# One-hots of the first edge loop kept in DRAM for the other three, and running sums scanned into PSUM

## The edit

Stage 1 still makes its one-hots on VectorE. ScalarE's queue now stores each of them, 128 x 896 bf16 (229 KB), to a DRAM tensor `hots`. In stages 2, 3 and 4 ScalarE's queue loads them from there into four buffers, which lie where `keys` was, and ScalarE casts them as before; the keys are no longer loaded in those stages. There are now 4 fp32r one-hot buffers in stages 2 to 4, apart from the PSUM buffers of the tiles, whose number stays. TensorE's columns go from 4 to 5.6 in stage 2 and from 3.6 to 4 in stage 4 on average; those of stages 1 and 3 stay. The running sums of stages 1, 2 and 3 and one more operand of stage 2 are written to PSUM where they went to SBUF, and transposed from there. In stage 2 the picks of tiles 4 and 5 stand at the end of the chunk.

```diff
@@ -52,9 +52,10 @@
 BIG = 1.0e30
 H0 = 14
 
-PE_COLS = ((7, 7, 7, 7, 8), (4,) * RING, (7, 7, 7, 7, 8), (4, 3, 4, 3, 4))
+PE_COLS = ((7, 7, 7, 7, 8), (6, 5, 6, 5, 6), (7, 7, 7, 7, 8), (4,) * RING)
 PE_MAX = max(max(c) for c in PE_COLS)
-BIT_BUFS = (3, 2, 3, 2)
+BIT_BUFS = (3, 4, 4, 4)
+LOOK = (3, 4, 4, 4)
 TILE_BUFS = (3, 2, 4, 2)
 TILE_BANKS = ((4, 5, 7), (4, 5), (2, 3, 4, 5), (4, 5))
 LN_EPS = 1.0e-5
@@ -134,6 +137,7 @@
         target = sb("target", [P, H1, 2], I16)
         one_hots = [sb(f"one_hot{b}", [P, H1, P], F32R) for b in range(max(TILE_BUFS))]
         bit_hots = [sb(f"bit_hot{b}", [P, H1, P], BF16)[:, :, :] for b in range(2)]
+        loaded_hots = [keys[:, b, 0:H1 * P].bitcast(BF16).rearrange("p (h n) -> p h n", n=P) for b in range(4)]
         work = sb("work", [P, 14, CH])
         (hT, qT, keep, qh, prod, u, d, Z, ph, O, mz_m, mz, nb, s_sb) = (work[:, k, :] for k in range(14))
         one_hot_lo = work[:, 5:7, :].rearrange("p a c -> p (a c)").bitcast(BF16).rearrange("p (j n) -> p j n", n=P)
@@ -259,7 +266,27 @@
             chunk = max(c for c in range(3 * RING) if first_tile(l, c) <= i)
             return chunk, i - first_tile(l, chunk)
 
-        one_hot_base = [tile_base[l] + sum(TILE_BUFS[0:l]) for l in range(LAYERS + 1)]
+        one_hot_base = [tile_base[l] + sum(LOOK[0:l]) for l in range(LAYERS + 1)]
+
+        def hots_of(l, t, i):
+
+            chunk, q = place(l, i)
+            c = bass.ds(chunk if t is None else t * RING + chunk, 1)
+            return hots[c, PE_MAX - PE_COLS[l][chunk % RING] + q, :, :].rearrange("o p n -> (o p) n")
+
+        def stores_of(t, i):
+
+            n = i // BIT_BUFS[0] + 1
+            return (n if t is None else t * (per_turn[0] // BIT_BUFS[0]) + n) * 16
+
+        def loads_before(l, b):
+
+            return sum(TURNS * per_turn[k] // 4 + (PE_COLS[k][0] + 7 + 3 - b) // 4 for k in range(1, l))
+
+        def loads_of(l, t, i):
+
+            n = loads_before(l, i % 4) + i // 4 + 1
+            return (n if t is None else t * (per_turn[l] // 4) + n) * 16
 
         def tile_no(base, l, t, i):
 
@@ -361,8 +386,9 @@
                             sp.wait_ge(bcast_ready, t * (RING * SH) + (r * SH + START))
                             sp.dma_start(shT[r], sh_split[c].rearrange("o k (g e) -> (o k g) e", e=CH)).then_inc(shT_loaded[r], 16)
 
-                        sp.wait_ge(one_hot_made, tile_no(one_hot_base, l, t, first_tile(l, max(r - 2, 0)) + START))
-                        load_keys(l, t, r + 2)
+                        if l == 0:
+                            sp.wait_ge(one_hot_made, tile_no(one_hot_base, l, t, first_tile(l, max(r - 2, 0)) + START))
+                            load_keys(l, t, r + 2)
                 for r in range(RING):
                     sp.wait_ge(outs_stored[r], 16 * (l + 1) * TURNS + START)
                 if l == 1:
@@ -457,24 +483,58 @@
 
             def cast_one_hot(l, t, i):
 
-                act.wait_ge(one_hot_made, tile_no(one_hot_base, l, t, i + 1 + START))
-                nc.scalar.activation(one_hots[i % TILE_BUFS[l]][:, :, :], bit_hots[i % BIT_BUFS[l]], ACT.Copy).then_inc(one_hot_cast, 1)
+                if l == 0:
+                    act.wait_ge(one_hot_made, tile_no(one_hot_base, l, t, i + 1 + START))
+                    nc.scalar.activation(one_hots[i % LOOK[l]][:, :, :], bit_hots[i % BIT_BUFS[l]], ACT.Copy).then_inc(one_hot_cast, 1)
+                    act.dma_start(hots_of(l, t, i), bit_hots[i % BIT_BUFS[l]].rearrange("p h n -> p (h n)"))\
+                        .then_inc(hot_stored[i % BIT_BUFS[l]], 16)
+                else:
+                    act.wait_ge(hot_loaded[i % 4], loads_of(l, t, i))
+                    if t is not None or i >= LOOK[l]:
+                        act.wait_ge(tile_ready, tile_no(tile_base, l, t, i + 1 - LOOK[l]))
+                    nc.scalar.activation(one_hots[i % LOOK[l]][:, :, :], loaded_hots[i % 4], ACT.Copy).then_inc(one_hot_cast, 1)
+                    if t is not None or i > 0:
+                        act.wait_ge(one_hot_cast, tile_no(one_hot_base, l, t, i))
+                        load_hot(l, t, i + 3)
+
+            def load_hot(l, t, i):
+
+                act.dma_start(loaded_hots[i % 4].rearrange("p h n -> p (h n)"), hots_of(l, t, i)).then_inc(hot_loaded[i % 4], 16)
+
+            def load_first(l):
+
+                if l == 1:
+                    for b in range(BIT_BUFS[0]):
+                        act.wait_ge(hot_stored[b], 16 * ((one_hot_base[1] + BIT_BUFS[0] - 1 - b) // BIT_BUFS[0]))
+                    act.wait_ge(one_hot_made, one_hot_base[1] + START)
+                else:
+                    for b in range(4):
+                        act.wait_ge(hot_loaded[b], 16 * loads_before(l, b))
+                    act.wait_ge(one_hot_cast, one_hot_base[l])
+                for i in range(4):
+                    load_hot(l, None, i)
 
             def cast_first(l):
 
-                for i in range(PE_COLS[l][0] + TILE_BUFS[l]):
+                if l > 0:
+                    act.wait_ge(parts_ready, PIECES * (l + 1))
+                for i in range(PE_COLS[l][0] + LOOK[l]):
                     cast_one_hot(l, None, i)
 
             def cast_next(l, t, r, which):
 
                 for i in tiles(l, r + 1, which):
-                    cast_one_hot(l, t, i + TILE_BUFS[l])
+                    cast_one_hot(l, t, i + LOOK[l])
 
             for q in range(PIECES):
                 std(q)
 
             act.wait_ge(zeros_ready, 1)
+            for c in range(NCH + 1, NCH + 3):
+                act.dma_start(hots[c].rearrange("k p n -> p k n"),
+                              qT.bitcast(BF16)[:, 0:H1 * P].unsqueeze(1).broadcast_to([P, PE_MAX, H1 * P])).then_inc(hots_zeroed, 16)
             cast_first(0)
+            act.wait_ge(hots_zeroed, 32)
             with act.Fori(0, TURNS) as t:
                 act.dma_start(q_edges[bass.ds(t * (RING * P * J), RING * P * J), :].rearrange("(p r a) f -> p r (a f)", p=P, r=RING),
                               qT.unsqueeze(1).broadcast_to([P, RING, CH])).then_inc(q_zeroed, 16)
@@ -484,6 +544,7 @@
                                   keep[0:P:D, :]).then_inc(keep_stored, 16)
                     cast_next(0, t, r, range(PE_MAX))
                     store(0, t, r, sums_chunks, CH)
+            load_first(1)
             for q in range(PIECES):
                 std(PIECES + q)
                 mix_copy(q, float(D) ** -0.5)
@@ -545,13 +609,13 @@
 
             def gather_tile(l, c, i, each=None):
 
-                b = i % TILE_BUFS[l]
+                b, hot = i % TILE_BUFS[l], i % LOOK[l]
                 pe.wait_ge(one_hot_cast, tile_at(one_hot_base, l, c, i + 1, each or PE_COLS[l][0]))
                 if c is not None or i >= TILE_BUFS[l]:
                     pe.wait_ge(tile_used, tile_at(tile_base, l, c, i + 1 - TILE_BUFS[l], each or PE_COLS[l][0]))
                 for h1 in range(H1):
                     for part in range(2):
-                        last = nc.tensor.matmul(banks[TILE_BANKS[l][b]][:, 0:H0 * D], one_hots[b][:, h1, :],
+                        last = nc.tensor.matmul(banks[TILE_BANKS[l][b]][:, 0:H0 * D], one_hots[hot][:, h1, :],
                                                 h_parts[:, part, h1 * H0 * D:(h1 + 1) * H0 * D],
                                                 start=(h1 == 0 and part == 0), stop=(h1 == H1 - 1 and part == 1))
                 last.then_inc(tile_ready, 1)
@@ -595,14 +654,17 @@
                 mix(q, bd_q)
 
             gather_first(1)
-            with pe.Fori(0, NCH) as c:
-                gather_next(1, c, range(2))
-                pe.wait_ge(prod_ready, c + 1)
-                pe.wait_ge(mz_ready, c + START)
-                for cols in SPANS:
-                    last = nc.tensor.matmul(acc_wide[:, cols], group_ones[:, :], prod[:, cols], start=True, stop=True)
-                last.then_inc(score_ready, 1)
-                gather_next(1, c, range(2, PE_COLS[1][0]))
+            with pe.Fori(0, TURNS) as t:
+                for r in range(RING):
+                    for i in tiles(1, r + 1, range(2)):
+                        gather_tile(1, t, i, per_turn[1])
+                    pe.wait_ge(prod_ready, chunk_no(0, t, r))
+                    pe.wait_ge(mz_ready, chunk_no(0, t, r, START - 1))
+                    for cols in SPANS:
+                        last = nc.tensor.matmul(acc_wide[:, cols], group_ones[:, :], prod[:, cols], start=True, stop=True)
+                    last.then_inc(score_ready, 1)
+                    for i in tiles(1, r + 1, range(2, PE_MAX)):
+                        gather_tile(1, t, i, per_turn[1])
             for q in range(PIECES):
                 mix(PIECES + q, bd_vo)
 
@@ -735,8 +797,9 @@
                 chunk, q = place(l, i)
                 v.wait_ge(keys_loaded[chunk % RING], keys_use(l, t, chunk) * 16)
                 by_pair = [P, H1, P // 2, 2]
-                if t is not None or one_hot_base[l] + i >= BIT_BUFS[l]:
```

(72 more changed lines are left out.)

## What the kernel has to compute

```python
h = jnp.maximum(_layernorm(x, axis=-1), 0.0)
x = x + _L0_gnn_ref(h, edge_attr_32, src, dst)
h = jnp.maximum(_layernorm(x, axis=-1), 0.0)
x = x + _L1_gnn_ref(h, edge_index, L1_gnn_Wq, L1_gnn_Wk, L1_gnn_Wv, L1_gnn_Wo)
h = jnp.maximum(_layernorm(x, axis=-1), 0.0)
x = x + _L2_gnn_ref(h, L2_gnn_W, src, dst)
h = jnp.maximum(_layernorm(x, axis=-1), 0.0)
x = x + _L3_gnn_ref(h, edge_index, edge_weight1, edge_attr_3, edge_attr_5, L3_gnn_W)
```

## The kernel as it stood

| | us |
|---|---|
| median of 3 runs (range) | 13893.1 (13877.3 to 13895.4) |
| the profiled execution | 13869.1 |
| its span in the trace | 13867.2 |
| GpSimd busy | 11498.1 (83%) |
| VectorE busy | 11170.5 (81%) |
| TensorE matmuls busy | 11075.0 (80%) |
| ScalarE busy | 3293.7 (24%) |
| stage 2 (from the load of the first q row at 3424.2 to the landing of the last gathered rows at 6846.2) | 3422, or 27.4 for a chunk |
| stage 3 (7047.7 to 10061.4, the same) | 3014, or 24.1 for a chunk |
| stage 4 (10216.4 to 13667.6, the same) | 3451, or 27.6 for a chunk |

### One profiled run, no edit

The page is one execution under the profiler, slowest core; times in us unless marked ns, Lnnn a source line. Parts: engine busy times, 40 slices in busy tenths (PEclk is TensorE's granted clock), DMA queues, the critical chain, the costliest instruction groups (busy, mean ns, idle before and its releaser), DMA issues.

```text
span 13867.2 us, 198598 instructions
## 1 busy us (share of the span) xinstructions
PE 11075.0 (80%) x49235; PEld 8972.2 (65%) x49235; DVE 11170.5 (81%) x15127; ACT 3293.7 (24%) x3628; POOL 11498.1 (83%) x19996
## 2 busy tenths in 40 slices
PE   7999999991666666666569999899859999999995
PEld 6888888881545554554458888888836666666663
DVE  8988989984999999999877777777757777777775
ACT  2222222220333333333222222222201111111110
POOL 6888888887888888888778888888878888888887
PEclk9999999995777777777789999999979999999997
DMA  3323333331232322223222222222222222222221
GB/s 106 86 82 94 94 94 91 81 86 37 73 84 71 83 76 81 77 77 80 57 65 66 67 70 70 71 68 67 62 45 50 57 50 55 52 55 53 55 53 34
DMA packets 863909, 963.05 MB, mean 69 GB/s; under 512 B 426441, under 2 KB 678253, under 8 KB 863105
## 3 DMA queue, kind: packets, MB, share of 16 engines
q1 hardware_dynamic: 396088, 456.93, 12.1%
q0 software_dynamic: 327744, 170.03, 8.6%
q10 hardware_dynamic: 139400, 330.44, 6.2%
HBM read 614.57 MB, written 341.90 MB: 69 GB/s over the span
## 4 chain that ended last, share of the span: by engine, by line
issue 48%; POOL 47%; DVE 2%; POOLq 1%; PE 1%; DMA 0%; ACT 0%; SPq 0%; DVEq 0%; ACTq 0%
POOL rows L418 33%; POOL work L423 11%; POOL outs L432 2%; POOLq L422 1%; POOL q_edges L397 1%; PE psum L554 0%; PE psum L631 0%; DVE work L935 0%; DVE work L937 0%; POOLq L416 0%; PE psum L592 0%; DVE rows L767 0%; DVE h_parts L710 0%; DMA idx<-src_c 0%; DVE work L703 0%
## 5 line engine op out<-in xcount | busy, mean ns | idle before, releaser
L418 POOL DMA_INDIRECT rows<-h_table,idx x9750 | 9651.2, 990 | 2093.0 <-POOL work L423 1701.5
L554 PE MATMUL psum<-h_parts,one_hot 128*128 128x448 f32 x38808 | 8674.5, 384 | 681.4 <-ACT one_hot L461 669.9
L554 PEld LDWEIGHTS psum<-h_parts,one_hot 128*128 128x128 f32 x38808 | 7609.7, 198 | 1582.1 <-issue 790.1
L461 ACT ACTIVATE one_hot<-bit_hot 128x896 fp32r<-128x896 bf16 x2177 | 2057.8, 951 | 6984.1 <-DVE bit_hot L740 6943.8
L761 DVE TENSOR_TENSOR tile_rows<-psum,h_mask 128x448 f32<-128x448 f32 x2772 | 1721.1, 621 | 925.5 <-PE psum L554 720.9
L631 PE MATMUL psum<-work,bd_t 128*128 128x512 f32 (+1 forms) x4500 | 1766.9, 521 | 191.6 <-DVE work L1133 110.8
L767 DVE TENSOR_REDUCE rows<-tile_rows 128x32 f32<-128x448 f32 x2772 | 1694.0, 611 | 0.0
L631 PEld LDWEIGHTS psum<-work,bd_t 128*128 128x128 f32 x4500 | 823.2, 196 | 915.0 <-issue 596.9
L423 POOL MEMSET work<- 128x32 f32 x9750 | 1404.0, 144 | 3.6
L1118 DVE TENSOR_TENSOR work<-psum,work 128x800 f32<-128x800 f32 x1125 | 1102.7, 989 | 318.5 <-PE psum L622 250.0
L740 DVE TENSOR_TENSOR bit_hot<-keys,target 128x896 bf16<-128x896 int16 x2177 | 1343.6, 617 | 11.0 <-issue 11.0
(11 more groups left out here) (176 smaller groups left out, 6020.9 us busy)
## 6 DMA issues: line engine op xcount, KB each, us to landing
rows<-h_table,idx POOLq DMA_INDIRECT x9750
sums<-outs ACTq DMA_DIRECT2D x375, 400.0 KB, 2.4
dwin<-keep_rows SPq DMA_DIRECT2D x1500, 100.0 KB
attn<-outs ACTq DMA_DIRECT2D x125, 800.0 KB, 3.4
dwin<-dst_w SPq DMA_DIRECT2D x500, 100.1 KB
edge_in<-pattern_c SPq DMA_DIRECT2D x125, 400.0 KB
q_edges<-work ACTq DMA_DIRECT2D x25, 2000.0 KB
edge_in<-q_edges SPq DMA_DIRECT2D x125, 400.0 KB
```

The costliest lines, as they stand in the source:

```text
L418: nc.gpsimd.indirect_dma_start(out=rows[:, r, j * D:(j + 1) * D], out_offset=None, in_=h_table[:, :], in_offset=bass.IndirectOffsetOnAxis( ...
L461: nc.scalar.activation(one_hots[i % TILE_BUFS[l]][:, :, :], bit_hots[i % BIT_BUFS[l]], ACT.Copy).then_inc(one_hot_cast, 1)
L554: last = nc.tensor.matmul(banks[TILE_BANKS[l][b]][:, 0:H0 * D], one_hots[b][:, h1, :], h_parts[:, part, h1 * H0 * D:(h1 + 1) * H0 * D], st ...
```

## Measured

The kernel now needs 2.5% less time.

The changed kernel takes 13540.9 us (median of 4, 13532.5 to 13545.8) against 13894.3 us for the kernel before (13877.3 to 13895.9, 4 runs with the first three). The ratio is 0.9748, interval 0.9732 to 0.9763: 353 us or 2.5% faster.

The account below looks back on a forecast made before the run. GpSimd's successive gathers were taken to set the pace in every stage, with VectorE's serial chain holding stage 2 and TensorE limiting stage 4. 13893 - 150 - 170 - 10 + 20 = about 13580 us, range 13380 to 13790.

Parts of the forecast that it names:

- Stage 3, forecast 150 us less: Stage 3: without line 740's one-hot beside them, gathers follow by 1.26 us; a chunk takes 22.9 us for 24.1, saving 150.
- Stage 2, forecast 170 us less: Stage 2: GpSimd alone would reach 24.9 us a chunk, but VectorE's serial chain holds it at 26, saving 170 us.
- The feared low clock: Slower kernel: in stage 2 tile banks and low clock hold the scores, 28.5 us a chunk; total 14000 us; slower 0.10.
- Stage 4, forecast 10 us less: Stage 4: TensorE, busy 3226 of 3400 us, gets 0.4 tile more, so most of GpSimd's gain is lost; 10 us saved.
- Stage 1, forecast 20 us more: Stage 1: the one-hot stores add DMA traffic while GpSimd, TensorE and the one-hots stay; 20 us lost.

## Review

### Why the prediction came near, and where its steps missed

The main cause, outright: in the kernel before, GpSimd's gathers set the pace, and VectorE's one-hot compares both held them up and filled VectorE. In stage 3, 300 of 1698 gathers started inside a compare and lasted 1231 ns on average, the others 955. Without the compares the mean fell from 1003 to 953 ns, and 50 ns on the stage's 2225 gathers are 111 of the 124 us gained there. In stage 2, room on VectorE, from the missing compares and from faster transposes, let TensorE take 1.6 gathers a chunk off GpSimd (153 us). In stage 4 GpSimd has 21 gathers a chunk at 1.288 us where it had 21.4 at 1.299: 95 of 98 us. With the compares put back on VectorE, while the one-hots still came from DRAM, the kernel took 13983.7 us for 13540.9; this overstates their share, as stage 2 then has 5.6 compares a chunk and had 4 before. What the four one-hot buffers and their loads ahead bring by themselves was not tested apart; with the compares back they leave at most 33 us in stage 3, where two traces of the same code differ by 25.

- **Stage 3, forecast 150 us less, measured 124.** The step was that a compare slows GpSimd. It holds: with the compares back stage 3 lost 91 of the 124 us; with a VectorE sum of 954 ns in their place, 859 us of added work, it lost nothing (3067.2 for 3068.4 us). Only the size was off: the forecast took 1.26 us from one gather to the next plus 0.5 us a chunk, 22.9 us; measured are 17.8 x 2300 / 1771 = 23.1 us. The Trainium skill, in "SBUF — State Buffer", section "Who interferes with whom", says that a VectorE instruction with two inputs in SBUF contends with a GpSimd instruction that reads SBUF, and that a `tensor_reduce` never does on this chip. These traces agree on both: a gather lasted 995 ns on average with the compares and 953 with the sums. The same passage infers that a `tensor_tensor` does not hold up the making of DMA descriptors; here gathers issued by GpSimd, which read their indices from SBUF, did grow, and the measurement decides.
- **Stage 2, forecast 170 us less, measured 153.** The step was that VectorE's chain would take over from GpSimd, at 26 us a chunk; it did, at 26.1. How the 26 was made up was partly luck. The forecast had VectorE busy near 22 us a chunk and some 4 us of waits; the trace has 2873 / 119 = 24.1 us busy and 1.9 idle. The low figure comes from its stretch of 3250 to 6900 us, which holds more than the loop: 24.1 us busy a chunk before, where 3600 to 6700 us alone gives 2866 / 3100 x 27.4 = 25.3. Both halves of the change were needed: moving the columns alone, with compares on VectorE, made the stage 207 us longer than before; relieving VectorE alone, with four columns, made it 39 us shorter. Without the quicker transposes nothing is left of the gain: with the sums back in SBUF stage 2 took 3724.9 us, as before (3725.5). The feared low clock did not come: the granted clock went up, from 0.77 to 0.88, with 1.6 tiles more.
- **Stage 4, forecast 10 us less, measured 98. This step failed.** It said that TensorE, busy 95% of the time, would eat most of GpSimd's gain with 0.4 tile more. GpSimd kept the pace instead, and nearly all of its gain counted (27.8 to 27.05 us a chunk). TensorE's busy time was not a floor: it went from 26.4 us a chunk (2373.8 / 2500 x 27.8) only to 26.8 (2476.0 / 2500 x 27.05), though 0.4 tile of 2.88 us is 1.15. The granted clock rose from 0.97 to 1.00, and TensorE's idle time, 5% of the stretch before, went to 1%. Moving the columns alone gained 62 us there, and putting the compares back cost 41 of the 98.
- **Stage 1, forecast 20 us more, measured 45.** The term had the right sign for the wrong cause. It laid the loss on the stores' traffic; the DMA share did rise from 0.33 to 0.50, but with the stores kept and only stage 1's sums back in SBUF the stage ended at 3160 us for 3153 before, and the kernel took 13501.3 us for 13540.9. The sums in PSUM, which the forecast took as free, cost about 40 us there. They do it by timing: in 200 to 3000 us 631 gathers start inside a VectorE compare, where it was 552 before and 568 with those sums back in SBUF. Why the shorter transpose makes the two meet more often is open.

The forecast gains sum to 310 us; the stages' marks give 330 and the medians 353. Stage 4 had 88 us too little gain, and stages 3, 2 and 1 had 26, 17 and 25 too much, so that errors of 156 us cancel to 20. Most of the rest is the traced execution of before, 25 us below its median. That the total came within 39 us (13580 for 13541) is in part luck.

### What to carry to other kernels

Where GpSimd issues indirect gathers back to back, look for the VectorE operations that run while a gather starts; what one engine costs another shows in the other's mean duration (1003 ns, and 953 without the compares), not in its idle time. Data that a busy engine computes anew may be cheaper from DRAM even at 229 KB a tile, where DMA has room (here its share rose to 0.50 at most). Moving work between engines pays only after the engine in between has been relieved, so measure the two parts apart: here one alone lost 207 us and the other alone gained 39. And TensorE's busy share of 95% at a granted clock of 0.97 was no limit yet here: it did more tiles a chunk in 26.8 us busy where it had needed 26.4.

### What the runs showed that I had not expected

- A VectorE sum of 954 ns, 900 times in stage 3, left a gather at 953 ns. A compare of 618 ns, as often, made it 995. In stage 3 with those compares, gathers that started 0.1 to 0.2 us after a compare did lasted 1.24 to 1.34 us; those that started up to 0.1 us before one lasted at most 0.96.
- Transposes of 128 x 800 f32 by VectorE into SBUF take 973 to 1017 ns from PSUM and 1622 to 1669 ns from SBUF in the same stage, while the scans take 1.87 to 1.89 us to either.
- The traffic went from 963 to 1599 MB with no loss that the traces show; the DMA engines were busy 0.50 of the time in stage 1.
- TensorE's clock rose with its load: in stage 2 the granted clock was 0.75 in the changed kernel with 4 tiles a chunk and 0.88 with 5.6, and the mean of a 512-column score matmul fell from 1141 ns before to 639 ns after. These are means of stretches at its two levels, 2.4 and 1.2 GHz.
